# A re-planned factorization-machine tower: a gathered duo comes third, layer 1 goes in two parts, 19 product places, 41 folds on GpSimd

### Which function is being tuned?

```python
e = stack([tbl_f[ids[:, f]] for f in range(40)], axis=1)      # 2048 x 40 x 64
p, q = e[:, rowidx], e[:, colidx]                             # 780 pairs i < j
z = einsum('bie,fie,bif->bi', p, param, q)                    # param 64 x 780 x 64
h = concatenate([z, dense_ctx], axis=1)                       # 2048 x 796
h = maximum(h @ W_top1 + b_top1, 0.0)                         # 512
h = maximum(h @ W_top2 + b_top2, 0.0)                         # 256
y = h @ W_top3                                                # 2048 x 1
```

### What does the change do?

Counts in the plan strings, before and after: reductions on VectorE 121 and 103, on ScalarE 247 and 243, folds on GpSimd 30 and 41 (60 and 82 units); products 800, duos 80, sums 92 in the plan (and one in the tail) are the same. The layer pieces between units are 21 and 33, since each of the four blocks of layer 1 comes as groups 0 to 3 and, some units later, groups 4 to 6; the running sum stays in the same PSUM bank. The duos made from tables are 0, 1 and 3 in place of 0, 1 and 2; duo 2 now holds two other fields, is gathered first and stands third, ahead of the last one from tables. `prods` has 19 places for 17 and `emb` 14 for 18. A gather's wait for the gather before it stands after its first issue in all chunks, where it stood ahead of it in chunks 1 to 3. The first three units wait until the 0/1 matrices have been made from the ids that lie in their ring place. The order of batches within each chunk is new, and so is the place of each product.

```diff
-FIELD_AT = list(range(34, 40)) + list(range(34))
-HOT = [0, 1, 2]
+FIELD_AT = list(range(34, 38)) + [0, 1, 38, 39] + list(range(2, 34))
+HOT = [0, 1, 3]
...
 ORDER = (
-    "f f aaad adaa ddad f f aada f adda f adaa f f aada f adda f aaad f adda f adpp adaa f "
+    "f f aaaa adaa f aada f ddpp f adda f adaa f f aada f adda f adaa f aaaa f aapp f adaa "
...
-    "adpp aapp f aaaa f aaaa f appa f ppaa f pppp f aapp ppaa f f aapp f f f f adpp adaa f",
+    "aadd aapp f aaaa f aapp appa f daaa f f pppp f aapp f dppa aapp f f f f f aaaa ppaa f",
...
 PE_PLAN = (
-    "dd..d.d...ds..dbsbb.....d......d........s...d...s....d...s.....d...s.....d...s...s....d....s...d...."
+    "ddd...d...ds..dbsbdb.........d......s...d.....s...d.....s....d....s........s...d...s....d...s....d.."
...
-PRODS = 17
+PRODS = 19
...
-PLACES = 18
+PLACES = 14
...
-LAYERS = [("h1", n, groups) for n in range(H1 // P) for groups in (range(NG),)]
+LAYERS = [("h1", n, groups) for n in range(H1 // P) for groups in (range(4), range(4, NG),)]
...
-                    if n and i == (0 if c else 1):
+                    if n and i == 1:
                         _, landed_last, times_last = staged(*GATHERS[n - 1])
                         pool.wait_ge(landed_last, 16 * 2 * BT * (times_last + 1))
...
                 if n >= RING:
                     pe.wait_ge(prod_done, n - RING + 1)
+                else:
+                    pe.wait_ge(dve_ones, (2 * PIECES - len(ACT_ONES)) * (n + 1))
+                    pe.wait_ge(act_ids_copied, n + 1)
```

More of the change, by code:

```diff
@@ L60 @@
-    "aaaa aaad f f aaad f appa f aapp f aaaa ddaa f f f f f ddaa aadd f adad f aapp f f",
-    "aaad f aaad adda aapp f f f aada f adad adad f aapp adad f ddad aaaa adda adda f aapp aadd aadd f "
-    "adpp aapp f aaaa f aaaa f appa f ppaa f pppp f aapp ppaa f f aapp f f f f adpp adaa f",
+    "f f aaaa adaa f aada f ddpp f adda f adaa f f aada f adda f adaa f aaaa f aapp f adaa "
+    "f aaad f aada f aaaa f f f aaad f aada aada aapp f f f f adpp dppa f adaa aapp f f",
+    "f f adaa daad f aaaa appa dada f ddaa ddda ppaa ppda dppa aadd f addd aaaa adaa f ppaa f appa f f "
@@ L63 @@
+    "aaaa adad aapp f f adaa f f adad f aaad f aaad f dapp f ddaa f f aadd ppda f aada f f",
+    "f f aadd daaa aaaa f ppda f dppa daaa ppaa dppd f ppaa ddad aada addd f adaa f aada adda ddaa appa f "
+    "aaaa daad f appa aaad f f f aapp f adaa ppaa f f f f f ppaa f adad f aadd aapp f f",
+    "aaad f aaaa adda f aapp f f appa f adad adad f aapp adad f ddad aaaa adda appa f aapp appd addd f "
+    "aadd aapp f aaaa f aapp appa f daaa f f pppp f aapp f dppa aapp f f f f f aaaa ppaa f",
 )
 PE_PLAN = (
-    "dd..d.d...ds..dbsbb.....d......d........s...d...s....d...s.....d...s.....d...s...s....d....s...d...."
@@ new lines @@
+    ".s......d...s.......s...d...t...s......d...s......s........s...d.....s.....s.....s...d...s......t..."
+    "..d.....s....s.....s.....s.....d....d...sd.....d...d...s...sd.....sd.....sd.....t...d...s...d....l.."
+    "......l.....ds.....d...l........l.....d...s...t....d....l....s....l.....sd.....d...s...l.....s...l.."
+    "...d...s.....st.....d...s.....l.....s.....sd.....l.....s...l.....sd.....s...t...s.....s...d...d...d."
+    "..sd.....d...sd.....sd.....sd.....sd.....t...d...s...l.....s...l.....d....d...l.....s.....l.....d..."
@@ L77 @@
+    "d...t....s...d...l.....s...l.....d...l......s...l.....d...l.....s...d...t..s....l.....s.....s.....sd"
+    ".....l.....s.....s.....sd.....st.....s.....s...d...sd.....d...d...d..s....sd.....d...s...d.....d...s"
+    "...d....d...s...sd.....t...s...d...l.....s...l.....d...l.....s...l.....t...d...l.....s.....l.....d.."
+    ".l.....s...l.....sd.....t...s.....d...l.....s...d...l.....s.....s.....s.....sd.....t...l.....s.....s"
+    ".....s.....s.....s...."
 )
 DVE_PLAN = (
-    "...........................r......r.......r........r........r...r........r........r........r........"
@@ L81 @@
[L81 to L89, removed]
+    ".......................r........r........r........r........r......r.......r.......r.........r......."
+    "r.........r.........r......r........r..................r......r................r..............r....."
@@ new lines @@
+    ".......r...........r.............r...........r.......rr........r.....r........rr........r........r.."
+    ".........rr....r....r.....r........r...rr.....r...r.............r.............rr..........r.....r..."
+    "..r........r.....r...........r............r........r.....r.....r.....r...........r...r.....r...r...."
+    "........rr..........r...............r......rr.....r...r........rr......r...r........rr.....r........"
+    "r....rr...............r...................................r......r.............r....r........r......"
@@ L90 @@
+    ".....r..........r...........r......rr.....r...r........rr.....r...r...........rr..........r........r"
+    "r.....r...r.....r.....................r..........................r.................................."
+    "..."
 )
 ACT_PLAN = (
-    "xxxxxxxrxrrxrrrxrrrxrrxrrrxrrzrxrrxrrrxrrrrxrrrxrrrxrrrzrxrrrrrrrxrrrxrrrrrrrxrxrxrzrxrxxzxrxrrxrxrx"
-    "rrxrrxrrxrxrrrxrxrrxrrxrxrrrxrrxrrxrrrzrxrrxrrxrxrxrrrrxrrrrrrrxrrrrxrzrrrrxrxrrxrxrrxrzxxrxrrxrxrrx"
-    "rxrrxrxrrxrxrrrxrrxrrxrxrrrxrrrxrxrrxrrxrrzrxrxrrxrrxrrrrrrrxrrrrrxrzrrrrxrxrrxrxrrxxrxzrrxrxrxrxrxr"
@@ L96 @@
-    "rxrrxrrxrrrxrrrrrxxrxrrrxrxrrrxrzrrxrxrrxrrxrxrxrrrrrxrrxrrrrrrrrxrxzrrrrrr"
+    "xxxxxxxxrrxrrrxrrrxrrrxrrrrxrrzrxrrxrrrxrrrrxrxrrrxrrrrrzrxrrrrrrxrrrxrxrrrrrrrzrxxrrxrxrxrzxxrrxrxr"
+    "xrrxrrrrxrrxrxrrrrrxrxrrxrxrrrrrxrxrrxrzrrrrxrrxrrrxrxrrrxrrrxrrxrrrxrrxzrrxrrxrxxrrxrxxzxrxrrxrxrxr"
+    "rrrrrxrxrxrrrrrxrxrxrxrrxrrrrrxrxrrrrzrxrxrrxrrxrxrrrxrrrrrxrxrrrrzxrxrrrxrxrxrxrxrxzrrxrrxrxrrxrxrr"
+    "xrrxrxrrrrrxrxrrrrxrxrxrrrzrrxrxrrrrrxrrxrxrrxrrxrrxrrxrrrzxrxrxrrrrrrr"
 )
 POOL_PLAN = (
-    "gggggggggggggggfggggggggfggfggggfgfgggggggfggfgggggfggfgggfggfgfggggfgfgggfgfgggggfgggfggggfgggfgfff"
@@ L101 @@
-    "fffffff"
+    "ggggggggfggggggfgggggggfggffgfggggfggfffgggfgfggfggggggfggfgggggfgfffgfggggfgggfggfgfggfggfggggfgfgg"
+    "fgggfffggfffffffff"
 )
 SLOT_PLAN = (
[L105 to L112, removed]
+    "ghijklmnopqrsabcdefghijklmnopqdefgraslmnobjchafgripkdesbcjoqnhikprflgbdescmjhiknqapbdegloshmiknjrqad"
@@ new lines @@
+    "eglfpbijknohmcsrefglaqdhknopjbiefglmscknoprabeijqdfglmhnsaoprickbeaopsjhnfcqikrdabeoglhjpsfmncqdabeo"
+    "krgihjcdnqpfmlabeosgikrcdhjnqpfegoslmaibkqrhcjfdglosnmpeiakbcjhglfqdmpcghjsreialnomaeilkpbcgnoeiklhf"
+    "seinorqmbcdjafhklprgsmeafhkidjnglpromqfhikbcspoedgjnalfhmqcrinkeopsbmdgafhljoqeikncrspbadgmfhjloeqrk"
+    "nabpsdigfhjlocekqrmabnpjdfgishlcebkjnpoqgrmchlsdfaeijnpbkogrhqdmlsaeficpkbgjnhqcfipmolkrdgchnjqsfaim"
+    "eobjqrafimcphlnsekdocimpbgjcimprlnaqfhosbcgjeimprkdfhosaqlcnbdfkrgeiajhosmpclnqbdfkhegirajcompslnqdf"
@@ L113 @@
+    "hkbegacolmpsjidfnqhrkacgobelmhnqripsjbelofdkhmnqcgarbejlsfoipdkmhacgrnqbfesjliohdkmpcagrnbqefsjdkmpl"
+    "iohgrebcqansjfklmpidoharnqsegbcjdimpfklaroqsbhcgjndeimafklpbhoqrscgidejnmafbklphoqrsgidejncabfmhklpo"
 )
```

### Where does the old version spend its time?

How to read it: one execution, slowest core, us unless ns; L and a number is a source line. 1 busy time by engine, 2 the same in 40 slices (tenths; PEclk the granted TensorE clock), 3 DMA queues, 4 the chain that set the end, 5 groups by cost and what they waited for, 6 DMA issues and landing times. The chain is left out here.

```text
span 1175.7 us, 22395 instructions
## 1 busy us (share of the span) xinstructions
PE 1158.0 (98%) x5490; PEld 419.5 (36%) x5490; DVE 1073.3 (91%) x964; ACT 1042.8 (89%) x8077; POOL 745.2 (63%) x803
## 2 busy tenths in 40 slices
PE   8999999999999999999999999999998999999999
PEld 3333333333334333333333333333333333333333
DVE  8599999999999999999999998999998988989970
ACT  7399989999599999999789999999988989999651
POOL 6766776567767567657767867686677576626410
PEclk9999999999999999999999999999999999999999
DMA  4243323223222222224222222222222222211200
GB/s 120 54 126 100 79 74 79 66 77 73 65 77 53 57 69 73 63 76 136 64 78 65 52 69 64 73 73 66 76 65 65 57 64 58 57 49 54 56 10 1
DMA packets 50868, 80.32 MB, mean 68 GB/s; under 512 B 13817, under 2 KB 14073, under 8 KB 50481
## 3 DMA queue, kind: packets, MB, share of 16 engines
q1 hardware_dynamic: 31016, 58.65, 16.3%
q0 software_dynamic: 19712, 20.22, 9.3%
q10 hardware_dynamic: 8, 0.01, 0.0%
HBM read 78.82 MB, written 0.01 MB: 67 GB/s over the span
## 5 line engine op out<-in xcount | busy, mean ns | idle before, releaser
L543 ACT ACTIVATE prods<-prods 128x64 f32<-128x64 f32 x3952 | 953.8, 301 | 43.9 <-DVE prods L675 42.5
L543 ACT ACTIVATION_READ_ACCUMULATOR prods<-prods 128x1 f32 x3952 | 882.2, 248 | 0.0
L675 DVE TENSOR_TENSOR prods<-ring,kept 128x1024 f32<-128x1024 f32 x428 | 495.9, 1226 | 31.8 <-PE ring L787 31.7
L452 POOL DMA_INDIRECT stage<-tbl,idx x384 | 363.5, 947 | 193.7 <-issue 159.5
L675 DVE TENSOR_TENSOR prods<-ring,emb 128x1024 f32<-128x1024 f32 x372 | 431.0, 1230 | 31.6 <-PE ring L781 30.9
L786 PE MATMUL ring<-raw,emb 64*128 64x512 f32 x856 | 420.7, 614 | 0.8
L787 PE MATMUL ring<-raw,emb 64*128 64x512 f32 x856 | 421.3, 615 | 0.0
L780 PE MATMUL ring<-emb,raw 64*128 64x512 f32 x744 | 366.8, 614 | 3.2 <-ACT emb L505 1.5
L781 PE MATMUL ring<-emb,raw 64*128 64x512 f32 x744 | 367.3, 616 | 0.0
L452 POOL DMA_INDIRECT kept<-tbl,idx x232 | 219.7, 947 | 120.6 <-issue 92.7
L786 PEld LDWEIGHTS ring<-raw,emb 64*128 64x128 f32 x856 | 142.3, 186 | 240.3 <-issue 122.9
(11 more groups left out here) (55 smaller groups left out, 318.8 us busy)
## 6 DMA issues: line engine op xcount, KB each, us to landing
raw<-param_b SPq DMA_DIRECT2D x200, 256.0 KB
stage<-tbl,idx POOLq DMA_INDIRECT x384
kept<-tbl,idx POOLq DMA_INDIRECT x232, 2.5
W<-W1g SPq DMA_DIRECT2D x2, 1792.0 KB
prods<-tbl SPq DMA_DIRECT2D x6, 224.0 KB
W<-W2t SPq DMA_DIRECT2D x1, 512.0 KB
idx<-ids_t SPq DMA_DIRECT2D x1, 240.0 KB, 5.9
prods<-tbl SPq DMA_DIRECT2D x6, 26.0 KB
```

The lines of the kernel that those rows point to most:

```text
L452: pool.indirect_dma_start(to[:, t, E * (f % 2) : E * (f % 2) + E], None, tables[f], bass.IndirectOffsetOnAxis(ap=idx[:, c, f, t : t + 1], ...
L543: op = act.activation(part, part, ACT.Copy, accum_out=sums[:, t, at : at + 1])
L675: dve.tensor_tensor(prods[:, PROD_AT[n], :, :], ring[:, n % RING, :, :], by, ALU.mult).then_inc(prod_done, 1)
```

### What were the times without the change?

| | |
|---|---|
| median of 3 runs | 1176.03 us (1175.66 to 1178.72) |
| the profiled execution | 1177.51 us, its span 1175.7 us |
| busy: PE, DVE, ACT, POOL | 1158.0, 1073.3, 1042.8, 745.2 us |
| granted TensorE clock | 0.999 of full speed |
| first and last VectorE product | start at 30.0 and 1139.0 us |
| last VectorE instruction (a reduction) | starts at 1140.11 us, takes 1.22 us |
| VectorE busy, 60 to 100, 100 to 200 | 40.00 of 40, 100.00 of 100 us |
| VectorE busy, 800 to 1000 | 183.56 of 200 us |

### Faster or slower?

Faster: a run takes 0.6% less time than it did.

The kernel after takes 1169.65 us (median of 5 runs, 1168.57 to 1171.6) against 1177.03 us of the kernel before in 5 runs: a ratio of 0.994, 95% interval 0.9926 to 0.9955. It is faster, by 7.4 us and not by 30. The profiled execution took 1170.17 us, its span 1168.4 us, 7.3 us under the span before.

What follows compares the result with a forecast made beforehand. The prediction took VectorE as the bound: 1176 us, less 20 for reductions moved off it, less 12 from holes, plus 2 at the start, gave 1146 us, with a range of 1130 to 1163 us.

Steps and rivals of the forecast that it cites:

- 18 reductions off VectorE: 20 us, all on the path: On VectorE, taken as the bound: removing 18 reductions at 1.14 us each shortens the path by 20 us.
- The split of layer 1 and more places take 12 us out of the holes: At layer 1 blocks: parts of 3.6 and 2.7 us, nearly covered by the ring, and 19 product places save 12 us.
- The start costs 2 us: At the start: last duo from tables about 3 us later, third product sooner; 2 us lost on balance.
- The tail: Behind the last product: the tail of 34 us stays as it was.
- The strongest way to the other side: GpSimd's folds and 14 duo places make duos late; VectorE's new holes exceed 32 us: about 1184 us; slower by over 0.3%: 0.07.
- the 57 us of the estimate: On GpSimd: eleven more folds at 5.1 us each, some 57 us, fit an engine busy 745 of 1176 us.

### Why was the prediction wrong?

**The main cause.** TensorE's work in its given order, handed over through three PSUM places (the ring), allows hardly more than the kernel before already had. With all of VectorE's reductions made light (each reads 64 of its 1024 columns), which takes away nearly all of their work, and much of ScalarE's and GpSimd's row sums too, the kernel before still took 1160.5 us and the kernel after 1160.9 us (one run), and in the chain of work that ended last TensorE had 99% and 98% of the span. The kernel before stood about 15 us above that floor, so no plan that only moves reductions could win 30 us.

**"18 reductions off VectorE: 20 us, all on the path" was the step that failed.** The prediction multiplied a count by 1.14 us and took VectorE for the one bound because its steps filled about 1045 of 1111 us. (921 steps of 1.14 us are 1050 us; that changes nothing.) Making 18 of the 121 reductions light in the kernel before, which takes 17.6 us of work off VectorE, left the time where it was (ratio 1.0001, 0.9988 to 1.0013), and VectorE's wait for TensorE grew by 14.5 us. A reduction needs no new unit, so it fills the time in which TensorE is at a field sum (1.86 us) or a layer block (6.28 us). Taken out of such a place it leaves a hole.

That TensorE was the partner should have been read from the profile. In stretches without a reduction both engines repeat every 6.50 us, in the kernel before too: five units and a sum on TensorE, five products and an idle 0.75 us on VectorE.

```profile
1106.95 5.75 DVE L675 TENSOR_TENSOR prods<-ring,emb 128x1024 f32<-128x1024 f32 x5 [0.75 <-PE ring L781]
1113.45 5.75 DVE L675 TENSOR_TENSOR prods<-ring,emb 128x1024 f32<-128x1024 f32 x5 [0.75 <-PE ring L781]
```

The Trainium skill, Perfetto Trace Analysis, Identifying the Most-Contended Engine, says that the busy share of matmuls is not a good measure of how close TensorE is to its limit. By that rule the 98% on the profile's page prove nothing, and they were set aside for such a reason ahead of the prediction; here the cost of a unit and of a sum, added over one period (5 x 0.86 + 1.86 = 6.16 of 6.50 us), gave the answer that the share could not. The Trainium skill, Perfetto Trace Analysis, Optimization Strategy, says that a gap which repeats on the engine that should be saturated can mean too few buffers for the next tile. The repeating hole of 0.75 us is such a gap; that more ring places would close it was not tried.

**"The split of layer 1 and more places take 12 us out of the holes" failed too, in its size and in its reason.** The prediction held that three ring places cover about 3.4 us of a block of 6.28 us, and nearly all of a piece of 3.6 or 2.7 us. With all row sums made light, which takes nearly all of the cover away, a whole block left a hole of 4.7 us and its two pieces 2.4 and 1.8 us. So the ring covers about 1 us of a block or piece (an estimate: its length, less the hole, less 0.2 to 0.6 us of light reductions). The kernel before says the same where two full reductions stand beside a block: 6.28 - 2.34 - 2.85 = 1.1 us. That hole of 2.85 us is the one that seemed to fit 6.28 - 3.4; the two reductions were left out of the account. What kept the other holes small was reductions: the kernel before had four of them beside ten of its twelve blocks, the kernel after has three beside eleven of its twelve pairs of pieces. All holes at layer 1 came to 12.4 us before and 13.0 us after, so there were hardly 12 us to take, and none were taken. Over all, waiting for TensorE did not fall by 12 us but rose by 10.1 us (62.6 to 72.7).

Putting the whole blocks of layer 1 back into the kernel after, with VectorE's order left as it was, costs 40 us (1209.6 us against 1169.7). There only one reduction stands beside a block, which leaves VectorE idle for 4.2 us, where a pair of pieces leaves 1.1 us, and the reductions that stood beside the first piece make TensorE wait 25.9 us. So the split and the move of reductions hang together, but the 40 us are not what the split is worth: whole blocks with reductions placed for them were not tried in the kernel after.

**"The start costs 2 us" was right in direction.** The duo gathered first is saved only behind ScalarE's table work, at 32.35 us, and the last duo from tables follows at 41.19 us. The third product does come sooner, as forecast (34.15 against 38.17 us), but the ninth begins 3.7 us later (56.4 against 52.7); in two other executions with each start it stood at 53.5 and 55.9, and at 52.0 and 50.8, a mean difference of about 3.5 us over the three.

**The tail was right.** From the start of the last product to the end it is 36.7 us in both. (The forecast's 34 us are counted from the end of the last reduction.)

**Where the 7.3 us come from.** From the ninth to the last product the kernel before took 1086.3 us, and 1070.9 us with light row sums; the kernel after 1075.3 and 1066.5 us. So the time above TensorE's floor fell from 15.4 to 8.8 us, a gain of 6.6; the floor itself fell by 4.4 us; the start lost 3.7 us. Together 7.3 us, the difference of the two spans. The four executions come from different sets of runs, in which the kernel before differed by up to 3 us, so the 6.6 and the 4.4 us are no more exact than that. The first gain is not all one of reductions: in the profile of the kernel before, VectorE had a single hole of 4.3 us ahead of 900.12 us, where TensorE had waited 4.04 us for a gathered duo, and no hole of this kind and size is in the profiles of the kernel after and of the two kernels with light row sums. Why that duo came late was not tried. That the rest of the first gain comes from a better mix of reductions with sums, and the second from the split and the order of batches, is argued from where the holes lie and was not tried apart.

**The strongest way to the other side did not come about.** GpSimd took the eleven further folds (154.1 to 210.6 us, the 57 us of the estimate) without making duos late: TensorE waited 3.9 us for gathered data, against 5.5 us before. But in the chain that ended last in the kernel after, GpSimd has 19% of the span beside TensorE's 68%, so its gathers and folds are close to the path. With the field sums made narrow (128 of 512 columns) in the kernel after, those waits were 19.8 us and that kernel took 1151.2 us. What 19 places for products, 14 places for duos and the gather's wait are worth alone was not tried.

### What carries over to other kernels?

When two engines hand over through few places, price the busier one's spare work by what it covers, not by its length: a step that runs while the partner is at something else is free, and moving it away wins nothing. Before forecasting a gain from relieving an engine, add up the partner's work over one repeating period; if it comes near the period, the partner's floor caps the gain. Read what a block of the partner costs from all of its places, with the steps beside each, and not from one hole: here one hole of 2.85 us stood for twelve, ten of which were 0.6 to 0.8 us. When such a block is moved, joined or split, the steps that cover it have to move with it.

### What did the runs show of the hardware?

The same relief is worth very different amounts beside different partners: narrow field sums on TensorE won 15 to 18 us with full row sums and 89 us with light ones, though waits for gathers and a lower clock have a part in this. In the bare stretches TensorE's own work of 6.16 us took 6.50 us, in the kernel after as in the one with light row sums, so 5% went into hand-over through the ring and switches between kinds of matmul even where VectorE had time to spare. Where TensorE had waited, its clock could fall: in the kernel before, behind a wait of 4.04 us at 897.93 us, the pairs of matmuls from 899.02 to 901.57 us start 0.85 us apart, in place of 0.43 us: the lower of the clock's two levels, 1.2 in place of 2.4 GHz. The kernel after with whole blocks or with narrow sums, whose TensorE waited most, was granted 0.992 and 0.988 of the clock in its profile, the kernels before and after 0.999 and 1.000.
